# Two transformer layers on one core: another order and another layout of V in the chunked recurrence

**Profiler page.** The page is one execution under the profiler, slowest core; times in us unless marked ns, Lnnn a source line. Parts: engine busy times, 40 slices in busy tenths (PEclk is TensorE's granted clock), DMA queues, the critical chain, the costliest instruction groups (busy, mean ns, idle before and its releaser), DMA issues. The chain is left out here.

```text
span 3520.1 us, 52956 instructions
## 1 busy us (share of the span) xinstructions
PE 2437.4 (69%) x17626; PEld 1257.2 (36%) x17627; DVE 1555.5 (44%) x2945; ACT 1238.2 (35%) x2133; POOL 320.6 (9%) x348
## 2 busy tenths in 40 slices
PE   3888706664576585675645668888887599899990
PEld 1444403442233233232223432222222455566660
DVE  3666411222775586576562326565653311111123
ACT  1222202222255365455435324454544411233320
POOL 0000060004000000000000220000000060000006
PEclk9878858997788797787868878899998599999995
DMA  8000022223645534634641662122210031211115
GB/s 245 30 0 0 0 84 82 86 83 83 167 82 121 124 55 106 132 53 98 121 68 37 217 163 63 49 69 57 57 55 3 2 124 41 85 45 46 45 42 143
DMA packets 385412, 278.39 MB, mean 79 GB/s; under 512 B 226400, under 2 KB 360688, under 8 KB 383216
## 3 DMA queue, kind: packets, MB, share of 16 engines
q1 hardware_dynamic: 372592, 241.64, 27.4%
q0 software_dynamic: 12672, 34.62, 3.3%
HBM read 149.63 MB, written 126.39 MB: 78 GB/s over the span
## 5 line engine op out<-in xcount | busy, mean ns | idle before, releaser
L2383 DVE TENSOR_REDUCE R<-PS 128x1 f32<-128x512 f32 x512 | 323.3, 685 | 175.8 <-PE PS L1332 173.9
L1811 ACT ACTIVATE R<-PS 128x1024 f32<-128x1024 f32 x256 | 260.7, 1020 | 245.5 <-PE PS L1347 244.9
L1482 PE MATMUL PS<-EXP,R 128*128 x576 | 274.9, 601 | 0.0
L1332 PE MATMUL PS<-EXP 96*128 96x512 bf16 x512 | 193.9, 420 | 76.2 <-DVE R L2383 48.2
L1222 PE MATMUL PS<-R,EXP 32*32 32x512 f32 x1536 | 187.5, 631 | 64.4 <-DVEq L2329 61.8
L1644 ACT ACTIVATE EXP<-PS 32x512 f32<-32x512 f32 x256 | 150.5, 588 | 185.0 <-PE PS L1207 182.2
L2517 DVE TENSOR_TENSOR R<-R,PS 128x512 f32<-128x512 f32 x72 | 49.5, 688 | 371.9 <-PE PS L1482 371.9
L1207 PE MATMUL PS<-EXP 128*24 128x64 f32 x4096 | 85.6, 248 | 150.2 <-ACT EXP L1635 149.2
L1347 PE MATMUL PS<-EXP 97*128 97x512 bf16 x512 | 163.5, 406 | 32.6 <-DMA EXP<-R 30.8
L1635 ACT ACTIVATE EXP<-PS 32x512 f32<-32x512 f32 x256 | 150.2, 587 | 64.8 <-PE PS L1186 62.3
L1357 PE MATMUL PS<-R,EXP 128*32 128x512 f32 x1024 | 150.3, 662 | 2.2 <-ACT R L1811 2.2
(11 more groups left out here) (333 smaller groups left out, 4064.4 us busy)
## 6 DMA issues: line engine op xcount, KB each, us to landing
EXP<-stack SPq DMA_DIRECT2D x384, 64.0 KB, 2.2
qkv<-EXP SPq DMA_DIRECT2D x48, 256.0 KB
R<-qkv SPq DMA_DIRECT2D x24, 512.0 KB, 6.0
stack<-EXP SPq DMA_DIRECT2D x64, 192.0 KB, 2.7
xs<-WA SPq DMA_DIRECT2D x5, 2048.0 KB, 16.6
R<-xs SPq DMA_DIRECT2D x80, 128.0 KB, 2.0
ys<-R SPq DMA_DIRECT2D x80, 128.0 KB, 1.7
xs<-WA SPq DMA_DIRECT2D x4, 2304.0 KB, 17.7
```

The lines of the kernel that those rows point to most:

```text
L1332: nc.tensor.matmul(PS[:, s % 2, :], lhsT=q[0:SROWS, 0, hh, qt * P:qt * P + P], rhs=q[0:SROWS, 1, hh, :], start=True, stop=True).then_inc(m ...
L1482: last = nc.tensor.matmul(PS[:, bank, :], lhsT=XST[u][:, h, :], rhs=w[:, bass.ds(e, 1), h, :].rearrange("p e n -> p (e n)"), start=h == 0, ...
L1811: act.activation(PT[kt % 2][:, 2 * hp:2 * hp + 2, :], PS[:, 3 + 2 * hp:5 + 2 * hp, :], ACT.Exp, scale=DH ** -0.5).then_inc(exp_ready.sem, 1)
L2383: dve.tensor_reduce(MXS[n % 2][:, s:s + 1], PS[:, s % 2, :], AX.X, ALU.max)\
```

**Timings so far.**

| | before |
|---|---|
| median of 3 runs (lowest, highest), us | 3516.95 (3514.17, 3523.88) |
| the profiled execution's own time, us | 3521.88 |
| its span, us | 3520.1 |
| TensorE matmul busy, us | 2437.4 (69%) |
| VectorE busy, us | 1555.5 (44%) |
| ScalarE busy, us | 1238.2 (35%) |
| GpSimd busy, us | 320.6 (9%) |
| DMA packets, MB | 385412, 278.39 |
| packets under 512 B | 226400 |

**Computes.**

```python
q = silu(causal_depthwise_conv(x @ Wq, conv_q_w))      # k and v alike, 4 taps
gk = -exp(A_log) * softplus(x @ Wgk + dt_bias)
beta = sigmoid(x @ Wb + bb)
q = rope(l2norm(q), DK // 2); k = rope(l2norm(k), DK // 2)

def step(S, ins):
    q_t, k_t, v_t, g_t, b_t = ins
    S = S * exp(g_t)[..., None, None]
    pred = einsum('bhk,bhkv->bhv', k_t, S)
    delta = b_t[..., None] * (v_t - pred)
    S = S + k_t[..., None] * delta[..., None, :]
    o_t = einsum('bhk,bhkv->bhv', q_t, S)
    return (S, o_t)
...
o = o * rsqrt(mean(o * o, axis=-1, keepdims=True) + EPS)
o = o * gnorm_w * silu(g)
return o @ Wo
```

**Change tried.**

- V's convolution is turned: the projected values are the stationary operand and diagonal matrices of the taps (`CDV`) the moving one, so that V comes out with tokens on the partitions, as the chunks read it. V is stored and loaded in runs of 512 elements, and no longer goes through `RX` and `US`.
- The factor beta moves from V and from the keys' operand into `DT`; `ND` and `NBG` are gone, and `IDU` holds the negated identity.
- The solve, the store of its result and the load go by halves of the chunks.
- The output rows have two buffers (`OB`).
- SyncE's order is another: the first half's loads, then the output's load, stand ahead of V's and the gate's store.
- The experts' sum, the statistics and the norm of block `j + 1` are at the end of body `j` on VectorE; the squares of the output come behind the first update on ScalarE.
- The last full body is outside of the loop.

```diff
@@ SyncE @@
-                out(0, 3)
+                out(0, 5)
                 if outp:
                     save_input(j - 3)
-                out(3, 6)
+                out(5, 6)
...
                 if prep:
                     stage_store(j - 1)
-                out(6, 7)
                 if blk:
                     conv_store(j, 0)
+                    (loads of EGB and ROPE)
                 if prep:
-                    updates_store(j - 1)
-                out(7, 8)
-                if prep:
                     stage_load(j - 1, 0, chain)
-                    sp.wait_ge(kp_stored.sem, kp_stored.at(j, 0))
-                    updates_load(j - 1, 0)
+                out(6, 7)
+                if prep:
+                    updates_store(j - 1, 0)
                 if blk:
                     conv_store(j, 1)
-                    conv_store(j, 2)
+                if prep:
+                    sp.wait_ge(kp_stored[0].sem, kp_stored[0].at(j, 0))
+                    updates_load(j - 1, 0)
+                    updates_store(j - 1, 1)
+                if blk:
+                    sp.wait_ge(qk_stored.sem, qk_stored.at(j, 4))
+                    for m in range(2):
+                        sp.dma_start(RX[:, m, :, :] ...)
+                out(7, 8)
+                if chain:
+                    load_output(j - 2)
+                if blk:
+                    values_store(j)
                     sp.wait_ge(gs_ready.sem, gs_ready.at(j, 2))
                     sp.dma_start(gate_dram[j], ...)
-                if chain:
-                    load_output(j - 2)
-                if blk:
-                    (loads of RX, all three, EGB and ROPE)
                 if prep:
                     stage_load(j - 1, 1, chain)
+                    sp.wait_ge(kp_stored[1].sem, kp_stored[1].at(j, 0))
                     updates_load(j - 1, 1)
+            def values_store(j):
+                for g in range(2):
+                    sp.wait_ge(cv_ready.sem, cv_ready.at(j, 4 + g + 1))
+                    sp.dma_start(u_dram[j, g], CV[:, 2, g, :]).then_inc(stored.sem, 16)

@@ TensorE; its body has turn(j) ahead of predict(r2, 0) now @@
+            def convolve_values(g, bank):
+                for b2 in range(2):
+                    for h in range(KC):
+                        for tap in range(TAPS):
+                            for bp in range(4):
+                                last = nc.tensor.matmul(PS[32 * bp:32 * bp + 32, bank,
+                                                           C * b2 + P * h:C * b2 + P * h + P],
+                                                        lhsT=PRE[:, 2, h, 4 * b2 + bp, tap + 32 * g:tap + 32 * g + 32],
+                                                        rhs=CDV[:, h, tap, :], start=tap == 0, stop=tap == TAPS - 1,
+                                                        tile_position=(0, 32 * bp))
+                last.then_inc(conv_ready.sem, 1)

@@ ScalarE, start of a body @@
+                if blk:
+                    act.wait_ge(turned.sem, turned.at(j, 1))
+                    for h in range(KC):
+                        act.activation(XF[:, h, :], PS[:, h, :], ACT.Copy).then_inc(xT_ready.sem, 1)
+                D(0)
+                S(0)
                 if outp:
                     act.wait_ge(og_loaded.sem, og_loaded.at(o, 3))
-                    if chain:
-                        act.wait_ge(stage_stored.sem, stage_stored.at(r2 + 1, 0))
+                    act.wait_ge(qk_stored.sem, qk_stored.at(j if blk else NBLK, 0))
                     act.activation(OSQ, OT.rearrange("p i n -> p (i n)"), ACT.Square).then_inc(osq_ready.sem, 1)
-                D(0)
...
@@ VectorE @@
             def operands(r):
...
-                steps.mark(dve.tensor_tensor(
-                    US.rearrange("p c j v -> p (c j) v"), RV.rearrange("p v t -> p t v"),
-                    EGB[:, 1, :].unsqueeze(2).to_broadcast([P, TB, DH]), ALU.mult))
...
-            def solve(i0, i1):
-                for i in range(i0, i1, -1):
-                    x = PR2[:, 0:i * NCH * 3 * CH].rearrange("p (j c n) -> p j c n", j=i, c=NCH)
+            def solve(g):
+                cs = slice(HALF * g, HALF * g + HALF)
+                for i in range(CH - 1, 0, -1):
+                    x = PR2[:, 0:i * HALF * 3 * CH].rearrange("p (j c n) -> p j c n", j=i, c=HALF)
...
+                dve.sem_inc(solved.sem, 1)
...
                 G(0)
-                if blk:
-                    combine(j)
-                    ln_stats(j, stats, mv, stats_ready)
+                G(1)
                 if outp:
                     output_squares(o)
-                if blk:
-                    ln_rows(j, std_ready, sd, rs, mv, xn, norm_ready)
-                G(1)
-                if outp:
-                    output_gated(o)
                 if prep:
                     sums(r)
                     decays(r)
                 G(2)
+                if outp:
+                    output_gated(o)
...
                 G(6)
                 if prep:
-                    solve(CH - 1, 4)
+                    solve(0)
                 G(7)
+                if nxt:
+                    combine(j + 1)
+                    ln_stats(j + 1, stats, mv, stats_ready)
                 if prep:
-                    solve(4, 0)
-                    dve.sem_inc(solved.sem, 1)
+                    solve(1)
+                if nxt:
+                    ln_rows(j + 1, std_ready, sd, rs, mv, xn, norm_ready)
```

More of the change, by code:

```diff
@@ L205, in two_layers @@
         PRE = part(3, KC, B, PADT)
-        RX = part(3, DH, TB)
-        RQ, RK, RV = RX[:, 0, :, :], RX[:, 1, :, :], RX[:, 2, :, :]
+        RX = part(2, DH, TB)
+        RQ, RK = RX[:, 0, :, :], RX[:, 1, :, :]
+        CDV = part(KC, TAPS, P)
         EGB = part(2, TB)
@@ L216, in two_layers @@
         OT = WZ[:, 0, 0:NT * C].rearrange("p (i n) -> p i n", i=NT)
-        OGT = WZ[:, 0, 0:NT * C].rearrange("p (h n) -> p h n", h=KC)
+        OGT = CV[:, 0, :, :]
         GT = WZ[:, 0, NT * C:2 * NT * C]
-        OSQ = WZ[:, 1, 0:NT * C]
+        OSQ = CV[:, 1, :, :].rearrange("p h n -> p (h n)")
         PR2 = RX[:, 0:2, :, :].rearrange("p m d t -> p (m d t)")
-        US = WZ[:, 0, 0:TB * DH].rearrange("p (c j v) -> p c j v", c=NCH, j=CH)
         AM = part(CH, CH, NCH)
-        DT, ND = part(NCH, CH, CH), part(NCH, CH, CH)
+        DT = part(NCH, CH, CH)
         DEL, HEAD = part(CH, CH), part(NCH, CH)
@@ L226, in two_layers @@
         GM = part(NCH)
-        NBG = EG0
         OSS = part(NT * HEADS)
-        OB = part(2 * C).rearrange("p (b q v) -> p b q v", b=B, q=4)
+        OB = [part(2 * C).rearrange("p (b q v) -> p b q v", b=B, q=4) for _ in range(2)]
         NTOK = B * T // P
@@ L343, in two_layers @@
         gb_stored = tl("gb_stored", 2, 16)
-        stored = tl("stored", 7, 16)
-        rec_loaded = tl("rec_loaded", 6, 16)
+        qk_stored = tl("qk_stored", 4, 16)
+        stored = tl("stored", 3, 16)
+        rec_loaded = tl("rec_loaded", 5, 16)
         sq_ready = tl("sq_ready", 1)
@@ L350, in two_layers @@
         prep_ready = tl("prep_ready", 1)
[L351 to L354, removed]
+        solved = again(mixed, 2, 3 * NBLK)
+        stage_stored = tl("stage_stored", 2, 16)
+        kp_stored = [tl(f"kp_stored{g}", 1, 16) for g in range(2)]
+        zu_loaded = [tl(f"zu_loaded{g}", 5, 16) for g in range(2)]
         zk_loaded = [tl(f"zk_loaded{g}", 4, 16) for g in range(2)]
@@ L362, in two_layers @@
         ob_ready = again(squared, NCH, 2 * NBLK)
-        o_stored = tl("o_stored", 4 * NCH, 16)
+        o_stored = [tl(f"o_stored{n}", 2 * NCH, 16) for n in range(2)]
         zeroed = sem("zeroed")
@@ L582, in passes @@
             for j in range(3):
[L583 to L588, removed]
+                body(j, True, j > 0, j > 1, False, True)
+            with eng.Fori(3, NBLK - 1) as j:
+                body(j, True, True, True, True, True)
+            body(NBLK - 1, True, True, True, True, False)
+            body(NBLK, False, True, True, True, False)
+            body(NBLK + 1, False, False, True, True, False)
+            body(NBLK + 2, False, False, False, True, False)
         @block.sync
@@ L656, in load_output @@
             def load_output(r):
-                sp.wait_ge(o_stored.sem, o_stored.at(r + 1, 0))
+                for n in range(2):
+                    sp.wait_ge(o_stored[n].sem, o_stored[n].at(r + 1, 0))
                 for u in range(2):
@@ L672, in stage_store, with updates_store @@
                              ZT1.rearrange("p g d c n -> p (g d) (c n)")).then_inc(stage_stored.sem, 16)
-                sp.dma_start(u_dram[r].rearrange("c j p v -> p (c j) v"), US.rearrange("p c j v -> p (c j) v"))\
-                    .then_inc(stage_stored.sem, 16)
                 sp.dma_start(gm_dram[r].rearrange("g p c -> p g c"), GM.rearrange("p (g c) -> p g c", g=2))\
                     .then_inc(stage_stored.sem, 16)
[L678 to L682, removed]
```

(124 more changed lines are left out.)

73 lines of the change are left out of this document (22 added, 51 removed).

**Effect.** New time over old: 0.9615, so faster.

The changed kernel took 3389.82 us (median of 4 runs, 3369.95 to 3397.82) against 3520.41 us of the kernel before in the same comparison: ratio 0.9615, 95% interval 0.959 to 0.964. It is faster by 130.6 us. The ratio is the one on record; the quotient of the two medians is 0.9629.

What follows compares the result with a forecast made beforehand. Waits for late loads at each body's start were taken as the bound. 20 us of waiting plus 2 us of VectorE work a body, over seven bodies, gave 154 us less: 3363 us, 8 times in 10 between 3315 and 3425.

Steps and rivals of the forecast that it cites:

- What bounds a body: Recurrent phase: a body takes 126.8 us; neither VectorE, busy about 82 us, nor the chain of state updates fills it.
- What held the gate's load: Body's start: ScalarE stands 28.7 us a body until this load lands, issued behind the stores of all convolutions and the gate.
- 20 us of waiting gained a body: Boundary between bodies: VectorE loses 34 us on two waits; 14 us of idle estimated left, so 20 us gained.
- 2 us less VectorE work a body: Recurrent phase: V's product of 1.90 us and two small products leave VectorE, split solve pays part back; 2 us net.
- Seven bodies' worth for the phase: Whole recurrent phase, with its shorter first and last bodies, counted as 7 x 22 = 154 us gone.
- Fewer packets make the other loads land sooner: DMA queues: V's small pieces leave them, so the other loads land sooner; no size of its own given.
- The way to the other side: SyncE's queue waits for both solved halves: body starts held as long, 4 us a body on top, 3550 us; slower 0.06.
- The norm at a body's end: Body boundary: TensorE's first update now follows the next block's norm, one reason for the 14 us of idle VectorE left.

**Why the prediction was right, and where its sum was off.**

The forecast was 3363 us, with 3315 to 3425 as the range: 154 us less than the kernel before. The changed kernel takes 3389.82 us, 130.6 us less.

**What bounds a body: right.** The forecast said that neither VectorE's work nor the chain of state updates fills a body, and that the rest is a wait at its start for loads that SyncE issues late. The main cause of the gain is the order in which SyncE's queue and ScalarE's program meet at that boundary. The wait for the gate's load fell from 28.7 to 6.0 us a body and the body from 129.6 to 110.4 us. With the changed kernel's squaring of the loaded output put ahead of the first update again, and nothing else, it took 3433.5 us, ratio 0.9737 instead of 0.9615. With the output's load behind V's and the gate's stores, both halves' stores held for the whole solve and the norm at the body's start as well, it took 3453.2 us. With the rest of SyncE's queue as before on top it took 3493.04 us, ratio 0.9891: 2.76 of the 3.85 points are back. In this last kernel VectorE waited 30.0 us a body at the boundary, near the 31.8 us of the kernel before. A part of the 2.76 points can be the old queue's misfit with VectorE's new order, as SyncE stood 16.0 us a body for the block's input instead of 3.2 us.

**What held the gate's load: only half named.** The forecast put it behind the stores of the convolutions and the gate. In the kernel before, 22.1 us lay between the body's last output store and the output's load, and the stores of K, V and the gate were 8.1 us of them; the loads of the first half's operands, ahead of those stores, took 11.5 us. In the changed kernel both are out of the way, and the stretch is 9.7 us.

**20 us of waiting gained a body: right in sum, and that is luck in part.** The forecast left 14 us of idle VectorE at the boundary out of 34, so all 20 us were to come from there. Over three bodies the waits of VectorE there are 40.9 + 18.4 us, that is 19.8 us a body, out of (47.8 + 47.6) / 3 = 31.8: 12.0 us gained. The rest came from inside a body, which the forecast did not count. VectorE no longer waits 2.7 us for the norm's square root, waits 0.5 us instead of 2.7 us for that of Q's and K's norm, and no longer waits 2.4 us in all for ScalarE's last copies of two other chunks. The whole is 57.6 us in three bodies, 19.2 each. Of the 19.8 us left, 13.6 us are the wait for the first update, which stands behind the next block's norm, and 6.1 us are the wait for the squaring. Ahead of the latter is a term that the forecast did not price: SyncE waits 7.9 us a body for the last output stores, issued behind Q's and K's loads, before it may issue the output's load.

**2 us less VectorE work a body: wrong, and this is the step that failed.** V's product of 1.90 us and one small one of 0.22 us are gone (the other stayed, as a product into `DT`), but VectorE was busy 253.18 us in three bodies before and 253.99 us after, with 405 instructions instead of 369. The solve runs 28 instructions a body instead of 14; in the timelines its 14 took 13.4 us together, and the 14 of a half take 7.8 us, so 15.7 us for both: the 2.3 us more ate the 2.1 us saved. Seven bodies' worth of 2 us, 14 us of the forecast, were never there.

**Seven bodies' worth for the phase: right.** With the 19.2 us that a body gained, seven bodies make 134 us, and the medians differ by 130.6 us. The profiled pair does not check this closer: the phase lost 143 us there, and the rest of the program was 19 us longer.

**Fewer packets make the other loads land sooner: wrong as put.** The packets fell (385412 to 301593), and the output's and the gate's load did land in 4.2 and 5.9 us where they had taken 6.9 and 7.8 us. But with V stored and loaded in pieces of 64 bytes they landed in 3.9 and 5.1 us, and the kernel took 3403.5 us, 9 us more by the ratio, though it had 428569 packets, more than the kernel before. Small pieces cost SyncE's time at issue: V's two stores and the gate's behind them took 7.6 us instead of 1.3. With SyncE's queue in the old order, where those issues stand ahead of the load that ScalarE waits for, the same pieces cost 41.5 us between the medians (3493.04 to 3534.56 us) and the gate's wait rose from 27.1 to 33.0 us. The Trainium skill, "DMA: Bandwidth & Descriptors", Specifications, wants transfers of at least 512 B for full rate. The trace agrees that small pieces are slower in themselves: V's stores of 256 KB landed in 5.0 us (median of 16) in runs of 2 KB and in 9.0 us in pieces of 64 bytes. The runs add that the price in the kernel's time depends on what stands behind them in the queue.

**The way to the other side: did not come.** The forecast's rival was that SyncE, waiting for both solved halves, would hold the bodies as long as before. Its waits on the halves' stores were 2.6 us in three bodies, and those on the second half's solve 1.0 us. A wait of this kind did appear, the 7.9 us a body for the output stores, but the boundary's idle time fell all the same. That wait stands on the issuing side: by the Trainium skill, "DMA: Bandwidth & Descriptors", Anatomy of one DMA — SWDGE (gpsimd) path, a semaphore wait happens on the issuing sequencer before dispatch. The trace agrees: SyncE issued nothing from 1385.84 to 1393.79 us.

**The norm at a body's end** was taken in the forecast as a price of the change, as TensorE's first update follows it. With the norm at the body's start the kernel took 3377.28 us, ratio 0.9557 (0.9522 to 0.9593), against 0.9615 (0.959 to 0.964). The intervals just overlap, so the sign, some 20 us of price, is likely and not shown.

What stays open is how the gain divides between the output's load and the halves' stores, which were put back only together, and what V's new layout saved in the kernel before's own place for it. TensorE's clock is open too: over three bodies the granted clock rose from 0.82 to 0.91 of full speed with the change and was 0.83 in the variant with the old queue and V's pieces, and no run tells how much of the gain is a faster TensorE and how much the shorter wait itself.

**What to carry to other kernels.**

Where engines run in order and one queue issues all transfers, look for the load that the first link of the next round waits for, and read what is issued between its operand being ready and its issue: here 9.7 us in the changed kernel and 22.1 us in the kernel before. A change of layout that cuts packets is worth what those issues delay; behind the critical load the same pieces of 64 bytes cost 0.26%, with overlapping intervals, and ahead of it 1.37%. Splitting a serial piece of work in halves to send the first half early doubles its instructions, so take the price from the instruction count, not from the elements alone: here 14 more instructions on the same elements cost 2.3 us.

**What the runs showed of the hardware that was not expected.**

- The issue of a small DMA behind one of many small pieces is long. In the kernel before, the decay's store of 4 KB took 6.53 us to issue (median of 8) behind V's store of 64-byte pieces; in the changed kernel, with that store gone, it took 2.73 us behind the store of the operands alone.
- TensorE's granted clock over three bodies rose from 0.82 to 0.91 of full speed, with gaps of 1.42 and 9.70 us ahead of the first two updates' products where one of 16.83 us had been. The 64 records of such a product took 1.09 us in a body's middle and 1.92 us behind the gaps of 9.70 and 16.83 us. With V in pieces of 64 bytes the granted clock was 0.87. No run tells how much of the body's time this is.
